# Layer norm one group later in VectorE's list, output bias added by GpSimd: plain attentions of a four-layer kernel

## What was changed

VectorE's norm of sequence b+2 moves from group 2 to group 3 of its step, behind that group's maximum and ahead of its subtraction; this holds in attentions 0, 1 and 3. In layers 1 and 3 GpSimd adds the bias row to the residual once the norm has read it, ahead of the reciprocal root and the split of its step, and VectorE adds the projected heads to x in one operation ahead of group 3's subtraction, in place of one operation ahead of it and one behind it.

```diff
@@ GpSimd, attention, step
                     if has(1):
                         bring_values(ph, b + 1, 1 - p)
...
+                    if has(2) and layer is not None:
+                        output_bias(b + 2)
                     if has(3):
                         scale_of(ph, b + 3, 1 - p)
                     if has(2):
                         split(ph, b + 2, p)
+
+                def output_bias(b):
+
+                    pool.wait_ge(s["xn"], of(ph, "xn", b))
+                    pool.tensor_tensor(xb_of(b), xb_of(b), bo_row[:, layer, :], ALU.add)
...
+                if layer is not None:
+                    pool.wait_ge(ld_small, SMALL)
+                    output_bias(0)
                 bring_values(ph, 0, 0)
                 if layer is not None:
+                    output_bias(1)
                     scale_of(ph, 2, 0)
                 split(ph, 1, 1)
@@ VectorE
-            def add_bias_row(ph, b, p, bank_o):
-                dve.wait_ge(s["o_ps"], of(ph, "o_ps", b))
-                return own.mark(dve.tensor_tensor(t_row[:, p, :], bank_o[:, 0:D], bo_row[:, LAYER[ph], :], ALU.add))
-
...
-                        if g == 2 and has(2):
+                        if g == 3 and has(2):
                             scaled(ph, b + 2, p).then_inc(s["xn"], 1)
                         if g == 3 and has(-2) and layer is not None:
-                            t = add_bias_row(ph, b - 2, p, R_BANK)
+                            add(ph, b - 2, p, R_BANK)
                         if has(0):
                             shift(b, g, n)
...
-                        if g == 3 and has(-2) and layer is not None:
-                            need(t)
-                            dve.tensor_tensor(xb_of(b - 2), xb_of(b - 2), t_row[:, p, :], ALU.add).then_inc(s["x"], 1)
```

More of the change, by code:

```diff
@@ L190, in build @@
         onT = sb("onT", [P, 2, D])
-        t_row = sb("t_row", [P, 2, D])
         xp8 = p_sb[:, :, :, :].rearrange("p g j k -> p (g j k)")[:, 0:B * XP].rearrange("p (b w) -> p b w", b=B)
```

## The program it belongs to

```python
x = x + _L0_xattn_ref(_layernorm(x), ctx_1024, ctx_1024)      # softmax(q k^T / sqrt(8)) v, no projections
x = x + _L0_ffn_ref(_layernorm(x), ...)
x = x + _L1_xattn_ref(_layernorm(x), ctx_1024, ctx_1024, ...) # q, k, v with weights and biases
x = x + _L1_ffn_ref(_layernorm(x), ...)
x = x + _L2_xattn_ref(...); x = x + _L2_ffn_ref(...)
x = x + _L3_xattn_ref(...); x = x + _L3_ffn_ref(...)
# the end of the attentions of layers 1 and 3:
out = jnp.einsum('bhqk,bhkd->bhqd', attn, v)
return out @ Wo.T + bo
```

## Where the time went without the edit

| what | before |
|---|---|
| median of 3 runs | 769.33 us (768.62 to 770.74) |
| profiled execution | 770.65 us, span 768.9 us |
| busy over the span: PE, DVE, ACT, POOL | 79%, 77%, 66%, 38% |
| 158 to 186 us, in layer 1's attention: PE, DVE, ACT, POOL busy of 28.00 us | 27.30, 27.48, 24.00, 12.56 us |
| granted TensorE clock in that stretch | 1.00 |
| add of the bias row (L1912), x16 | median 0.281 us |

### Its profile

One profiled execution on the slowest core, in us unless ns is written; L12 is line 12 of the kernel. 1 busy time (PEld: TensorE's weight loads), 2 busy tenths in 40 slices (PEclk: granted clock), 3 DMA queues, 4 the chain that ended last, 5 costly groups with the idle time before them and its releaser, 6 DMA issues. The chain is left out here.

```text
span 768.9 us, 15978 instructions
## 1 busy us (share of the span) xinstructions
PE 606.6 (79%) x5148; PEld 495.1 (64%) x5148; DVE 595.3 (77%) x2612; ACT 506.4 (66%) x1101; POOL 289.4 (38%) x369
## 2 busy tenths in 40 slices
PE   6689878799798777777777553624987998999998
PEld 6466533566598666666666432423985667999998
DVE  7879899699717999999999999687557995333332
ACT  6567645588446787888888622210858887877785
POOL 5734101434035776767677655120014430000000
PEclk9889989799989899999999855555999999999999
DMA  4332545731300000000000210000060000000000
GB/s 137 40 45 8 145 139 90 195 83 31 55 1 2 1 1 2 1 2 2 1 1 2 64 41 8 0 0 1 2 220 0 2 2 1 5 6 8 5 5 8
DMA packets 37153, 26.19 MB, mean 34 GB/s; under 512 B 11286, under 2 KB 30798, under 8 KB 37071
## 3 DMA queue, kind: packets, MB, share of 16 engines
q1 hardware_dynamic: 37071, 25.18, 13.6%
HBM read 19.92 MB, written 3.67 MB: 31 GB/s over the span
## 5 line engine op out<-in xcount | busy, mean ns | idle before, releaser
L2196 DVE MATCH_REPLACE8 sb_shared<-sb_v,sb_shared 128x128 f32<-128x128 f32 x512 | 135.6, 278 | 0.0
L582 POOL TENSOR_TENSOR sb_rstd<-sb_ve,sb_minus_half 128x1 f32<-128x1 f32 x48 | 26.8, 558 | 267.8 <-DVE sb_ve L1884 208.8
L2190 DVE MAX8 sb_v<-sb_shared 128x8 f32<-128x128 f32 x512 | 110.6, 280 | 0.2 <-ACT sb_shared L1637 0.2
L1110 PE MATMUL bank<-sb_w,sb_hT 128*128 128x128 f32 x512 | 71.0, 283 | 32.4 <-ACT sb_id_rep L1646 32.4
L1742 ACT ACTIVATE sb_k_part<-bank,sb_b_col 128x128 f32<-128x128 f32 x256 | 70.6, 389 | 26.8 <-PE bank L1264 26.5
L1110 PEld LDWEIGHTS bank<-sb_w,sb_hT 128*128 128x128 f32 x512 | 64.3, 196 | 36.7 <-ACT sb_hT L1615 36.2
L2308 DVE SCALAR_TENSOR_TENSOR sb_x_res<-bank,sb_gates,sb_x_res 128x128 f32<-128x128 f32 x64 | 22.5, 351 | 72.1 <-PE bank L1272 72.1
L1081 PE MATMUL bank<-sb_ctx_tok,sb_w 128*128 128x128 f32 x512 | 71.4, 285 | 1.7 <-DVE sb_x_res L2096 1.7
L2051 DVE TENSOR_REDUCE sb_mx<-bank 128x4 f32<-128x512 f32 x96 | 65.4, 681 | 6.0 <-PE bank L860 5.5
L2059 DVE TENSOR_TENSOR sb_p_sb<-bank,sb_mx 128x512 f32<-128x512 f32 x96 | 65.8, 685 | 5.0
L1264 PE MATMUL bank<-sb_xnT,sb_w 128*128 128x128 f32 x512 | 68.9, 278 | 0.0
(11 more groups left out here) (329 smaller groups left out, 1403.7 us busy)
## 6 DMA issues: line engine op xcount, KB each, us to landing
sb_w<-in_L_ffn_w SPq DMA_DIRECT2D x16, 256.0 KB, 4.9
sb_k_st<-key_parts SPq DMA_DIRECT2D x64, 64.0 KB
sb_w<-in_L_ffn_W SPq DMA_DIRECT2D x16, 256.0 KB, 4.3
key_parts<-sb_k_part SPq DMA_DIRECT2D x6, 512.0 KB, 8.3
sb_k_part<-key_parts SPq DMA_DIRECT2D x4, 512.0 KB, 7.3
sb_k_st<-sb_k_part SPq DMA_DIRECT2D x48, 32.0 KB
sb_w<-in_L_ffn_W_down SPq DMA_DIRECT2D x2, 456.0 KB
sb_w<-in_L_ffn_W_up SPq DMA_DIRECT2D x1, 682.0 KB
```

The source lines that it names most:

```text
L1110: ins = pe.matmul(Y_BANK[1][:, 0:D], hT[:, e % 2, c, :], w2[:, e, c, :], start=(c == 0), stop=(c == NC - 1))
L2190: found[j] = own.mark(dve.max(v8[:, r, j, rnd, :], src[:, r, j, :]))
L2196: ins = dve.match_replace(sel[:, r, j, :], v8[:, r, j, rnd, :], src[:, r, j, :], TAKEN)
```

## Forecast, written ahead of the run

The prediction took a loop through all engines, with the norm on it, to set the steady steps; 6 us more for about 13 steps, about 1 us off for the saved add, gave 774.3 us, 8 in 10 between 765 and 778.

## Measured

New time over old: 1.0095, so slower.

The changed kernel takes 776.88 us (median of 4 runs, 775.44 to 777.25) against 770.04 us for the kernel before (4 runs): ratio 1.0095, 95% interval 1.0079 to 1.0112 (the medians alone give 1.0089, inside it). It is slower by 6.8 us.

The account below looks back on a forecast made before the run.

Parts of the forecast that it names:

- The loop: Steady steps: a loop through all engines sets the pace; with the norm later, about 7.6 us, 0.4 to 0.55 more.
- That it comes round through ScalarE: Steady steps: from TensorE's turn of the norm through ScalarE's ordered copies to the next scores takes 3.17 us, unchanged.
- The norm lies on it: Kernel before, steady steps: the norm is on the 7.12 us loop, 3.95 us of it from scores to TensorE's turn.
- The stretch of the norm by GpSimd: Norm in steady steps: takes 1.17 us beside GpSimd's split against a median of 0.346; the change takes that cost off.
- The saved addition: VectorE's 0.28 us add counts only in steps without a norm and at the two ends: about 1 us off.
- The size: Whole kernel: eighteen steps have a norm, about 13 count in full, adding 6 us; with 1 us off, 774.3 us.
- The other side: Steady steps: VectorE's own list sets the pace, steps fall by 0.4 us, time 763 us; faster by over 0.3%: 0.20.

## Review

### Why the prediction was right, and where it was not

The main cause of the measured 6.8 us is the place of the norm in the ordered lists. Put one group later on VectorE, it reaches TensorE's turn 4.41 us behind the scores of group 1 instead of 3.95, and the engines' lists close a loop behind it: a step of layer 1 went from 7.12 to 7.53 us. With the norm alone moved the step was again 7.53 us and the kernel 779.27 us against 769.63; with the bias on GpSimd and the norm left where it was, the step was 7.11 us and the time 769.33 us.

- **The loop.** The forecast was that the moved norm closes a loop through all engines of about 7.6 us a step in layer 1. Measured: 0.53 us from the scores of group 1 to their maximum, 2.80 over two groups, 0.60 to the norm, 0.43 for the norm, 0.05 to TensorE's turn of it, and 3.12 from there through ScalarE's copies to the next scores, together 7.53 us. The step grew by 0.41 us, and 0.4 to 0.55 was forecast. One term was off: the gap from the norm's end to its turn was read as 0.15 us from the kernel before, where TensorE came late by its own list; where it waits for the norm the gap is 0.05 us.
- **That it comes round through ScalarE.** Right. In the changed kernel ScalarE waits 1.32 us for the turned norm with a copy, an exponential and another copy behind it. With its copy of the norm one group later in its list, that wait was 0.19 us, the step 7.03 us and the time 769.93 us, the kernel before's within the interval; whether that move would have helped the kernel before too wasn't tried. With TensorE's scores taken out of the norm's way instead, and ScalarE left as it was, it got worse: 7.79 us a step, 780.34 us.
- **"The norm lies on it", said of the loop in the kernel before.** This step failed for the steady steps of layer 1. With GpSimd's second operation of the split shortened, so that the norm took 0.34 us, the step stayed at 7.12 us: TensorE's own list reached the turn at the same distance behind the scores, and the 3.95 us between them were TensorE's and not the norm's, which ended 0.15 us ahead of it in the kernel before. In attention 0 the long norm did cost something: there the steps went from 6.94 and 7.05 us to 6.78 and 6.79. At the beginning of attention 1 TensorE waited for it too. The forecast came out because the moved norm is late enough (4.41 us) to be on the loop whatever held it before.
- **The stretch of the norm by GpSimd.** Forecast as taken off by the change, and it was: 1.17 us before, 0.43 after. The relief was real and worth nothing in layer 1's steady steps, as the norm had slack there and lost more than all of it by its new place.
- **The saved addition.** 1 us was taken off for it. With this part alone the ratio was 0.9998 (0.9978 to 1.0018): no gain that could be measured; 1 us is 0.13% and would lie inside the interval. In the trace of the changed kernel it shows at the end of attention 1, where TensorE goes on 0.3 us sooner.
- **The size.** 13 full steps at 0.4 to 0.55 us, taken as 6 us, less 1 for the saved addition, made 774.3 us against a base of 769.33. In the profiled pair twelve steps in the middle of the attentions added 4.9 us and their beginnings 3.0, and the steps behind the last norm gave 1.8 back; 1.1 of these came in attention 0, which has no bias to add. So the three attentions added 6.1 us. The forecast of the step was sound; that the sum came this close is in part luck, as the beginnings and the ends had no terms of their own. The timed difference is 6.8 us; the 0.7 us between the two is less than stages without a changed instruction differ from one profiled execution to another (337.6 to 339.6 us for the longest of them).
- **The other side.** It was that VectorE's list sets the pace, with 763 us. It fell: VectorE, 11 us of work lighter, waited longer (10.4 us ahead of its maxima, 6.0 before), and the kernel grew slower.

### What to carry to other kernels

Before moving an instruction down a busy engine's list, measure the same point of two steps and add up the chain from one to the other: an engine that is busy 98% of a stretch may still have the slack, and an instruction on another engine that stands in order behind the moved one brings the delay round. If a result is to come later, move its readers in the other lists later too; here moving one copy on ScalarE one group later brought the time back from 776.88 to 769.93 us. A stretched instruction costs only what it lasts beyond the moment when its reader gets to it, and that can differ between the steady steps and the first ones of a stage. Shortening an instruction to test another also frees whoever waits for the shortened one: look for such waits before giving the whole gain to the other.

### What the runs showed of the hardware

A norm on VectorE (fp32, SBUF to SBUF, one tensor input) was not slowed by a fixed share beside GpSimd's fp32 operation but ended with it, in two steps that follow each other: started at 174.32 us it took 1.17 us, to 175.49, with GpSimd's ending at 175.41; started at 181.54 us it took 1.16, to 182.70, with GpSimd's ending at 182.61. With GpSimd's operation cut to 0.20 us it took 0.34. VectorE's subtraction, which reads PSUM, took 0.69 us at 177.08 in the changed kernel, in the middle of the same GpSimd operation, as it does elsewhere.

The Trainium skill's page "SBUF — State Buffer", section "SBUF: two separate sides", has an exclusive lock on a port pair that VectorE and GpSimd share, held for the whole instruction by whichever starts first, where VectorE's instruction is in a two-port mode or has two SBUF inputs. The trace agrees with such a lock: 1.17 us beside GpSimd, ending 0.08 us behind it, and 0.34 us alone. That the norm is in a two-port mode is not shown by a run here.

The granted TensorE clock of one stretch, 85 to 160 us, was 0.89 in the profile of the kernel before and 0.93 in that with GpSimd's split shortened.
